# Two inverse square roots of row statistics computed by GpSimd instead of VectorE, with a new order of steps

## The diff under test

The variance is aggregated on VectorE as before (`moments`). For stream 1's front (T_l.1) and stream 0's quantisation (A_la.0), GpSimd then makes variance plus epsilon, the seed and three Newton rounds, each instruction on the columns of both row tiles (`roots`), and VectorE waits for it where the root is used. The other roots stay on VectorE. The lists of steps of all five queues are ordered anew.

```diff
+            def moments(b):
+                after(seen["rows", b])
+                for j in range(NT):
+                    last = V.bn_aggr(mv[b][:, j, :], st[b][:, j, :])
+                    if j < NT - 1:
+                        link(last)
+                last.then_inc(mv_dve, 1)
+                after()
...
             def statistics_rms(b):
+                if b == 0:
+                    moments(b)
+                    dve.wait_ge(mv_dve, 2)
+                    return
                 variances(b, 1.0 + 1e-6, 1e-11)
                 seen["seed", b] = seed(rB[b][:, 0, :], rB[b][:, 1, :])
...
-                statistics(b, 1.0, 1e-5)
+                if b:
+                    moments(b)
+                else:
+                    statistics(b, 1.0, 1e-5)
 
             def norm_h(b):
-                after(seen["scales", b])
+                if b:
+                    dve.wait_ge(root_pool, 1)
+                else:
+                    after(seen["scales", b])
...
+                if b == 0:
+                    marks = [less_mean(j) for j in range(NT)]
+                    for j in range(NT):
+                        after(marks[j])
+                        largest(j)
+                    dve.wait_ge(root_pool, 2)
+                    after()
+                else:
+                    ready = seen["seed", b]
...
+            def roots(b):
+                w, y, t, half = (rB[b][:, r, :] for r in range(4))
+                k, eps = (1.0, 1e-5) if b else (1.0 + 1e-6, 1e-11)
+                pool.wait_ge(mv_dve, 1 if b else 2)
+                link(G.tensor_scalar(half, mv[b][:, :, 1], -0.5 * k, -0.5 * eps, ALU.mult, ALU.add))
+                then(G.tensor_scalar(w, mv[b][:, :, 1], k, eps, ALU.mult, ALU.add))
+                then(G.tensor_scalar(y.bitcast(i32), w.bitcast(i32), -0.5, RSQRT_SEED, ALU.mult, ALU.add))
+                for n in range(3):
+                    then(G.tensor_tensor(t, y, y, ALU.mult))
+                    then(G.tensor_tensor(t, t, half, ALU.mult))
+                    then(G.tensor_scalar(t, t, 1.0, 1.5, ALU.mult, ALU.add))
+                    last = G.tensor_tensor(y, y, t, ALU.mult)
+                    if n < 2:
+                        then(last)
+                last.then_inc(root_pool, 1)
```

Of the new order, the parts around the two roots (VectorE and GpSimd), the loads, and the last steps:

```diff
 SP
-        T_in.0 WL.0.0 T_in.1 WL.0.1 WL.0.2 WL.0.3 ...
+        T_in.0 T_in.1 WL.0.0 WL.0.1 WL.0.2 WL.0.3 ...
 DVE
-        ... SC.0.2 SC.0.3 WA.2.1 SC.0.4 WA.2.3 T_l.1 T_ln.1 SC.0.5 ...
+        ... SC.0.3 T_l.1 SC.0.4 WA.2.1 SC.0.5 T_ln.1 WA.2.3 SC.0.6 ...
-        ... YQ.0.1 SC.1.2 A_la.0 A_l.0 SC.1.3 SC.1.4 GU.0.0.0 ...
+        ... YQ.0.1 A_la.0 SC.1.2 A_l.0 SC.1.3 SC.1.4 GU.0.0.0 ...
-        ... OUT.0.0 OUT.0.1 H.1.0 ... H.1.7 OUT.1.0 OUT.1.1
+        ... H.1.7 OUT.0.0 OUT.0.1 OUT.1.0 OUT.1.1
 POOL
-        ... WT.1.2 WT.1.3 MB.0.10 MB.0.11 MB.0.12 MB.0.13 ...
+        ... MB.0.10 MB.0.11 T_l.1 MB.0.12 WT.1.2 MB.0.13 ...
-        ... MB.1.7 MB.1.8 ...
+        ... MB.1.7 A_la.0 MB.1.8 ...
 PE
-        ... Y2.0.6 Y2.0.7 H.1.0 H.1.1 H.1.2 Y2.1.0 ...
+        ... H.1.7 Y2.1.5 Y2.0.7 Y2.1.6 Y2.1.7
```

More of the change, by code:

```diff
@@ L25 @@
     SP: """
[L26 to L29, removed]
+        T_in.0 T_in.1 WL.0.0 WL.0.1 WL.0.2 WL.0.3 WL.1.0 WL.1.1 WL.1.2 BR.0 BB.0.2 BB.0.3 WL.1.3 WL.2.0 WL.2.1 WL.2.2 WL.2.3 BR.1 BB.1.0 WL.3.0 BB.1.1 WL.3.1
@@ L30 @@
+        BB.1.2 WL.3.2 WL.3.3 TAB WO BB.1.3 WI WL.4.0 WL.4.1 WL.4.2 WL.4.3 LOOKUP H.0.0 H.0.1 H.0.2 H.0.3 H.0.4 H.0.5 H.0.6 Y2.0.0 Y2.0.1 Y2.0.2 Y2.0.3 Y2.0.4
+        Y2.0.5 H.1.0 Y2.1.0 Y2.1.1 Y2.1.2 H.1.1 H.1.2 H.1.3 Y2.1.3 H.1.4 Y2.1.4 Y2.1.5 Y2.1.6 H.1.5 H.1.6 Y2.1.7 H.0.7 H.1.7 OUT.0.0 OUT.0.1 Y2.0.6 OUT.1.0
+        Y2.0.7 OUT.1.1
         """,
     PE: """
-        T_s.0.0 T_s.0.1 T_s.0.2 T_s.0.3 T_v.0 T_e.0.0 T_e.0.1 T_e.0.2 T_e.0.3 T_h.0.0 T_h.0.1 T_v.1 T_s.1.0 T_s.1.1 F_z.0.0 F_z.0.1 T_s.1.2 F_p.0 F_d.0.0 F_b.0
@@ L33 @@
[L33 to L40, removed]
@@ L41 @@
-        Y2.1.0 H.1.3 H.1.4 Y2.1.1 H.1.5 Y2.1.2 H.1.6 Y2.1.3 H.1.7 Y2.1.4 Y2.1.5 Y2.1.6 Y2.1.7
+        T_s.0.0 T_s.0.1 T_s.0.2 T_s.0.3 T_v.0 T_e.0.0 T_e.0.1 T_e.0.2 T_e.0.3 T_h.0.0 T_h.0.1 T_s.1.0 T_v.1 T_s.1.1 F_z.0.0 F_z.0.1 T_s.1.2 F_p.0 F_b.0 F_d.0.0
+        WM.0 T_s.1.3 BB.0.0 BB.0.1 C.0.0 F_d.0.1 BB.0.2 T_e.1.0 T_e.1.1 T_e.1.2 BB.0.3 T_e.1.3 C.0.1 T_h.1.0 SUM.0.0 C.0.2 WM.1 T_h.1.1 SUM.0.1 SUM.0.2 C.0.3
+        SUM.0.3 C.0.4 SUM.0.4 F_z.1.0 F_z.1.1 C.0.5 F_p.1 SUM.0.5 C.0.6 F_b.1 F_d.1.0 C.0.7 SUM.0.6 C.0.8 WM.2 SUM.0.7 F_d.1.1 C.0.9 SUM.0.8 C.0.10 SUM.0.9
@@ new lines @@
+        SUM.0.10 C.0.11 SUM.0.11 C.0.12 C.0.13 SUM.0.12 C.0.14 SUM.0.13 C.0.15 C.1.0 SUM.0.14 SUM.0.15 C.1.1 SUM.1.0 C.1.2 SUM.1.1 A_t.0.0 A_t.0.1 GU.0.0.0
+        C.1.3 SUM.1.2 GU.0.0.1 GU.0.0.2 C.1.4 GU.0.0.3 C.1.5 SUM.1.3 SUM.1.4 GU.0.1.0 GU.0.1.1 C.1.6 SUM.1.5 GU.0.1.2 GU.0.1.3 C.1.7 SUM.1.6 Qp.0.0.0 C.1.8
+        SUM.1.7 C.1.9 Qp.0.0.1 SUM.1.8 Dn.0.0 C.1.10 Qp.0.1.0 SUM.1.9 C.1.11 Qp.0.1.1 Dn.0.1 C.1.12 SUM.1.10 C.1.13 SUM.1.11 C.1.14 SUM.1.12 SUM.1.13 C.1.15
+        SUM.1.14 X_t.0.0 X_t.0.1 SUM.1.15 KV.0.0 A_t.1.0 KV.0.1 GU.1.0.0 Qt.0.0 A_t.1.1 GU.1.0.1 GU.1.0.2 GU.1.0.3 Qt.0.1 GU.1.1.0 A1.0 GU.1.1.1 Qp.1.0.0 WF
@@ L42 @@
+        O.0.0 GU.1.1.2 GU.1.1.3 Qp.1.0.1 O.0.1 Dn.1.0 Qp.1.1.0 LOOKUP Qp.1.1.1 X2_t.0.0 X2_t.0.1 Dn.1.1 H.0.0 H.0.1 H.0.2 X_t.1.0 X_t.1.1 H.0.3 KV.1.0 KV.1.1
+        Qt.1.0 Y2.0.0 Qt.1.1 H.0.4 A1.1 H.0.5 Y2.0.1 O.1.0 O.1.1 Y2.0.2 H.0.6 Y2.0.3 H.0.7 Y2.0.4 X2_t.1.0 X2_t.1.1 Y2.0.5 H.1.0 H.1.1 H.1.2 Y2.1.0 H.1.3 Y2.1.1
+        Y2.1.2 H.1.4 H.1.5 H.1.6 Y2.1.3 Y2.0.6 Y2.1.4 H.1.7 Y2.1.5 Y2.0.7 Y2.1.6 Y2.1.7
         """,
     ACT: """
-        T_s.0.0 T_s.0.1 T_s.0.2 T_s.0.3 T_v.0 T_e.0.0 T_e.0.1 T_e.0.2 CO T_e.0.3 WA.0.0 T_h.0.0 T_h.0.1 T_v.1 T_s.1.0 F_z.0.0 F_z.0.1 WA.0.2 T_s.1.1 F_p.0
@@ L45 @@
[L45 to L52, removed]
@@ L53 @@
-        H.0.2 KV.1.0 KV.1.1 H.0.3 H.0.4 H.0.5 H.0.6 H.0.7 X2_t.1.0 X2_t.1.1 H.1.0 H.1.1 H.1.2 H.1.3 H.1.4 H.1.5 H.1.6 H.1.7
+        T_s.0.0 T_s.0.1 T_s.0.2 T_s.0.3 T_v.0 T_e.0.0 T_e.0.1 CO T_e.0.2 T_e.0.3 T_h.0.0 T_h.0.1 T_v.1 WA.0.0 T_s.1.0 F_z.0.0 F_z.0.1 T_s.1.1 WA.0.2 T_s.1.2
+        F_p.0 F_b.0 F_d.0.0 F_e.0.0 WA.1.0 BB.0.0 T_s.1.3 BB.0.1 WT.0.0 BB.0.2 E.0.0 E.0.1 E.0.2 T_e.1.0 E.0.3 T_e.1.1 E.0.4 T_e.1.2 T_e.1.3 F_d.0.1 F_e.0.1
+        E.0.5 BB.0.3 E.0.6 WA.1.2 E.0.7 WT.0.1 WT.0.2 T_h.1.0 E.0.8 UD.0 T_h.1.1 E.0.9 E.0.10 WT.0.3 E.0.11 WT.1.0 WT.1.1 E.0.12 E.0.13 WA.2.0 E.0.14 E.0.15
@@ new lines @@
+        F_z.1.0 F_z.1.1 WT.1.2 E.0.16 E.0.17 WA.2.2 E.0.18 F_p.1 E.0.19 F_b.1 E.0.20 E.0.21 WT.1.3 E.0.22 E.0.23 F_d.1.0 WT.2.0 E.0.24 E.0.25 F_d.1.1 F_e.1.0
+        E.0.26 E.0.27 E.0.28 E.0.29 WT.2.1 E.0.30 E.0.31 E.1.0 WT.2.2 E.1.1 E.1.2 E.1.3 WT.2.3 E.1.4 E.1.5 WC.3.0 E.1.6 WC.3.1 UD.1 E.1.7 E.1.8 A_t.0.0 E.1.9
+        WC.3.2 E.1.10 E.1.11 GU.0.0.0 A_t.0.1 GU.0.0.1 E.1.12 E.1.13 E.1.14 E.1.15 GU.0.0.2 GU.0.0.3 GU.0.1.0 Gl.0.0 GU.0.1.1 E.1.16 E.1.17 E.1.18 E.1.19
+        GU.0.1.2 Qb.0.0 Qp.0.0.0 GU.0.1.3 E.1.20 E.1.21 Qp.0.0.1 E.1.22 Gl.0.1 E.1.23 E.1.24 Qb.0.1 E.1.25 Qp.0.1.0 Qp.0.1.1 E.1.26 E.1.27 E.1.28 WK.3.0 E.1.29
@@ L54 @@
+        WC.3.3 E.1.30 E.1.31 WK.3.1 WK.3.2 WK.3.3 X_t.0.0 X_t.0.1 WK.4.0 WK.4.1 KV.0.0 A_t.1.0 WK.4.2 KV.0.1 GU.1.0.0 A_t.1.1 GU.1.0.1 GU.1.0.2 GU.1.0.3 WK.4.3
+        GU.1.1.0 Gl.1.0 Qb.1.0 GU.1.1.1 Qp.1.0.0 GU.1.1.2 GU.1.1.3 LOOKUP Gl.1.1 Qp.1.0.1 Qb.1.1 Qp.1.1.0 Qp.1.1.1 X2_t.0.0 X2_t.0.1 H.0.0 H.0.1 X_t.1.0 X_t.1.1
+        KV.1.0 H.0.2 KV.1.1 H.0.3 H.0.4 H.0.5 H.0.6 H.0.7 X2_t.1.0 X2_t.1.1 H.1.0 H.1.1 H.1.2 H.1.3 H.1.4 H.1.5 H.1.6 H.1.7
         """,
     DVE: """
-        T_s.0.0 T_s.0.1 T_s.0.2 T_s.0.3 T_n.0.0 T_n.0.1 T_n.0.2 T_n.0.3 T_l.0 T_ln.0 T_s.1.0 WA.0.1 T_n.1.0 T_s.1.1 T_n.1.1 T_s.1.2 WA.0.3 T_n.1.2 WM.0 F_b.0
@@ L57 @@
[L57 to L60, removed]
@@ L61 @@
-        Qv.0.0 Qv.0.1 WN GU.1.1.1 WF GU.1.1.2 GU.1.1.3 Gl.1.1 LOOKUP O.0.0 O.0.1 X2a.0 X2.0 Dn.1.0 X2_t.0.0 X2_t.0.1 Dn.1.1 X1a.1 X1.1 H.0.0 KV.1.0 KP.1.0
-        KV.1.1 KP.1.1 A1.1 Qv.1.0 H.0.1 Qv.1.1 H.0.2 H.0.3 O.1.0 O.1.1 X2a.1 X2.1 H.0.4 H.0.5 H.0.6 H.0.7 X2_t.1.0 X2_t.1.1 OUT.0.0 OUT.0.1 H.1.0 H.1.1 H.1.2
-        H.1.3 H.1.4 H.1.5 H.1.6 H.1.7 OUT.1.0 OUT.1.1
+        T_s.0.0 T_s.0.1 T_s.0.2 T_s.0.3 T_n.0.0 T_n.0.1 T_n.0.2 T_n.0.3 T_l.0 T_s.1.0 T_ln.0 T_s.1.1 WA.0.1 T_n.1.0 T_n.1.1 T_s.1.2 WA.0.3 T_n.1.2 WM.0 F_b.0
@@ new lines @@
+        T_s.1.3 F_f.0.0 T_n.1.3 WA.1.1 SC.0.0 SC.0.1 F_f.0.1 SC.0.2 WA.1.3 WM.1 SC.0.3 T_l.1 SC.0.4 WA.2.1 SC.0.5 T_ln.1 WA.2.3 SC.0.6 SC.0.7 SC.0.8 SC.0.9
+        YQ.0.0 WM.2 SC.0.10 SC.0.11 F_b.1 SC.0.12 F_f.1.0 SC.0.13 SC.0.14 SC.0.15 SC.0.16 SC.1.0 SC.1.1 YQ.0.1 A_la.0 SC.1.2 A_l.0 SC.1.3 SC.1.4 GU.0.0.0
+        GU.0.0.1 SC.1.5 SC.1.6 GU.0.0.2 GU.0.0.3 GU.0.1.0 SC.1.7 Gl.0.0 GU.0.1.1 SC.1.8 GU.0.1.2 SC.1.9 GU.0.1.3 YQ.1.0 Gl.0.1 SC.1.10 SC.1.11 SC.1.12 Dn.0.0
+        SC.1.13 Dn.0.1 SC.1.14 SC.1.15 X1a.0 X1.0 SC.1.16 YQ.1.1 A_la.1 A_l.1 KV.0.0 KV.0.1 GU.1.0.0 KP.0.0 GU.1.0.1 GU.1.0.2 GU.1.0.3 KP.0.1 A1.0 WN Gl.1.0
@@ L64 @@
```

(26 more changed lines are left out.)

2 lines of the change are left out of this document (1 added, 1 removed).

## What the kernel has to compute

```python
h = tok(x)                                    # softmax over channels
h = h + scan(_layernorm(h))                   # selective scan; dt, B, C from projections
h = h + ffn(_layernorm(h))                    # bit-linear: rmsnorm, 8-bit rows, ternary weights
h = h + attn(_layernorm(h))
h = h + lookup_ffn(_layernorm(h))             # 512 -> 2048 -> 512

def _layernorm(x, axis=-1, eps=1e-05):
    m = jnp.mean(x, axis=axis, keepdims=True)
    v = jnp.var(x, axis=axis, keepdims=True)
    return (x - m) / jnp.sqrt(v + eps)

def rmsnorm(x):
    return x * jax.lax.rsqrt(jnp.mean(x * x, axis=-1, keepdims=True) + EPS)

def activation_quant(x):
    scale = 127.0 / jnp.clip(jnp.max(jnp.abs(x), axis=-1, keepdims=True), 1e-05, None)
    return jnp.clip(jnp.round(x * scale), -128, 127) / scale
```

## Baseline

| | |
|---|---|
| median of three runs | 362.07 us (361.83 to 363.34) |
| the profiled execution's own time | 363.35 us |
| its span (slowest core, core 0) | 361.5 us |
| spans of the cores | 357.7 to 361.5 us |
| mean granted TensorE clock, dies | 0.894 and 0.906 |
| TensorE matmul busy | 286.9 us (79%) |
| VectorE busy | 241.4 us (67%) |
| ScalarE busy | 237.3 us (66%) |
| GpSimd busy | 179.3 us (50%) |

### One profiled run, no edit

How to read it: one execution, slowest core, us unless ns; L and a number is a source line. 1 busy time by engine, 2 the same in 40 slices (tenths; PEclk the granted TensorE clock), 3 DMA queues, 4 the chain that set the end, 5 groups by cost and what they waited for, 6 DMA issues and landing times.

```text
span 361.5 us, 4395 instructions; the slowest of 8 cores (357.7 to 361.5 us)
## 1 busy us (share of the span) xinstructions
PE 286.9 (79%) x1472; PEld 195.5 (54%) x1472; DVE 241.4 (67%) x451; ACT 237.3 (66%) x395; POOL 179.3 (50%) x228
## 2 busy tenths in 40 slices
PE   6989854682884563697668489999989999999994
...
DVE  2313878899999999999999986484873143542011
ACT  1262699997889999899998968765645042134420
POOL 2000069994888688256967403617605762142231
...
DMA packets 6895, 34.21 MB, mean 95 GB/s; under 512 B 1062, under 2 KB 1594, under 8 KB 4054
## 3 DMA queue, kind: packets, MB, share of 16 engines
...
...
## 4 chain that ended last, share of the span: by engine, by line
PE 37%; DVE 10%; ACT 6%; issue 3%; POOL 3%; DVEq 0%; POOLq 0%
PE bank L750 8%; PE bank L727 8%; PE bank L675 6%; PE bank L628 4%; PE bank L688 4%; PE bank L708 3%; DVE sbuf L1135 2%; DVE sbuf L1128 2%; ACT L787 1%; POOL sbuf L1359 1%; PE bank L660 1%; PE bank L649 1%; PE bank L697 1%; DVE pm L1180 1%; ACT tbuf L901 1%
## 5 line engine op out<-in xcount | busy, mean ns | idle before, releaser
L1359 POOL TENSOR_TENSOR sbuf<-s1buf,sbuf 128x500 f32<-128x500 f32 x32 | 42.6, 1359 | 16.6 <-PE bank L600 16.3
L563 PE MATMUL bank<-bc,pick 96*128 96x250 bf16 x72 | 15.9, 313 | 31.5 <-DVE sbuf L1128 21.2
L600 PE MATMUL bank<-ident,sbuf 128*125 128x128 f32 x224 | 36.3, 317 | 2.4 <-DVE sbuf L1128 2.2
L1359 POOL TENSOR_TENSOR sbuf<-sbuf 128x500 f32<-128x500 f32 x24 | 35.0, 1482 | 4.9 <-PE bank L600 3.6
L1135 DVE TENSOR_TENSOR_SCAN sbuf<-bank,sbuf 128x1000 f32<-128x1000 f32 x16 | 35.8, 2235 | 2.1 <-ACT bank L884 1.6
L600 PEld LDWEIGHTS bank<-ident,sbuf 128*125 128x125 f32 x224 | 33.6, 228 | 5.3 <-DVE sbuf L1128 2.9
L1128 DVE TENSOR_TENSOR sbuf<-sbuf,bank 128x1000 f32<-128x1000 f32 x28 | 32.8, 1171 | 0.0
L563 PEld LDWEIGHTS bank<-bc,pick 96*128 96x128 bf16 x72 | 5.6, 104 | 39.9 <-DVE sbuf L1128 25.4
L961 ACT ACTIVATE tbuf<-tbuf 128x500 f32<-128x500 int16 x8 | 5.0, 620 | 32.1 <-POOL tbuf L1426 32.0
L1340 POOL TENSOR_SCALAR tbuf<-ident,rinv 128x128 f32<-128x128 f32 x4 | 3.4, 840 | 42.7 <-DVE rinv L1087 42.7
L1426 POOL TENSOR_TENSOR tbuf<-tbuf 128x500 f16<-128x500 f32 x8 | 9.1, 1134 | 22.7 <-DVE tbuf L1274 21.7
...
## 6 DMA issues: line engine op xcount, KB each, us to landing
...
```

The costliest lines, as they stand in the source:

```text
L563: last = mm(bank[n][:, k * SEQ:(k + 1) * SEQ], one_hot, bc[b][:, :], start=True, stop=True)
L600: last = mm(bank[YBANK][0:TK, col0:col0 + P], sx[b][slot + cc][:, k * SEQ + j * TK:k * SEQ + (j + 1) * TK], ident[:, :], is_transpose=True ...
L1359: G.tensor_tensor(sx[b][step % SLOTS].rearrange("p (s n) -> p s n", s=2), dtu[b][:, c, :].unsqueeze(1).to_broadcast([P, 2, SEQ]), bb[:, 2 ...
```

## A guess before measuring

VectorE was taken to bound the kernel before 210 us, TensorE from about 221 us. Removing 1.98 and 1.6 us (3.6 us), less 0.8 us for hand-overs, gave a 2.8 us gain: 359.3 us, range 356.6 to 362.8 us.

## On the chip

The kernel now needs 0.66% more time.

| | before | changed |
|---|---|---|
| median of six runs each | 361.88 us (360.96 to 363.34) | 364.93 us (361.99 to 365.77) |
| ratio, with its 95% interval | | 1.0066 (1.0034 to 1.0098) |
| spans of the cores in the profiled execution | 357.7 to 361.5 us | 358.8 to 363.3 us |
| mean granted TensorE clock of its cores | 0.888 to 0.910 | 0.848 to 0.852 on cores 0, 1, 6, 7; 0.895 to 0.900 on the others |
| VectorE busy, slowest core | 241.4 us | 238.7 us |

What follows compares the result with a forecast made beforehand.

Steps and rivals of the forecast that it cites:

- VectorE bounds the stretch up to 210 us: Before 210 us VectorE is the limit, so work dropped there starts the TensorE-bound rest, from about 221 us, earlier by as much.
- two roots less save it about 3.6 us: On VectorE, 1.98 us removed in stream 1's front and an estimated 1.6 us in stream 0's quantisation.
- the scan's products "need not come later": GpSimd, idle 5.77 and 7.46 us near both places, takes 4.2 us per root without delaying the scan's products.
- the new late orders "only permute a full engine": New orders of the late TensorE steps only rearrange a fully busy engine and count as nothing.
- hand-overs would take 0.8 us: Taken off the 3.6 us: ScalarE's hand-overs with TensorE and GpSimd's products end some waits VectorE's work ended before.
- The strongest way to the other side: GpSimd's roots or weight rounding late, VectorE waiting about 2 us at two hand-overs, late TensorE gap: about 364 us.
- the forecast gain: Whole kernel: expected 2.8 us faster, at 359.3 us; chance of faster by over 0.5% 0.63.

## Review

### Why the prediction was wrong

The main cause in short: moving the two roots did bring VectorE 2.5 us forward by 144 us, and the second root, put in front of two GpSimd products that the next scan needs, cost it all of that within one scan.

**That VectorE bounds the stretch up to 210 us, and that two roots less save it about 3.6 us: nearly right.** The quantisation's reciprocal came 2.5 us earlier (median of the cores, 145.2 to 142.6 us). Ahead of the second root the lead was 1.3 us (stream 1's first scan, 130.3 to 129.0 us), where 1.98 was forecast for the first root; the second added 1.2 where 1.6 was forecast. Part of what is missing is in the rows: the normalising of stream 1's front, 1.00 us before, took 1.85 to 3.07 us, as it now met GpSimd's weight rounding and products, and on most cores it waited 0.59 us for the root.

**That GpSimd's idle time means the scan's products "need not come later": this step failed, and it is the main cause.** The 7.46 us of idle time stood behind GpSimd's ninth and tenth product of stream 1, not ahead of them. The changed order puts the 4.2 us root in front of these two. The forecast also left out the load queue: the changed order issues the last B rows, which these two read, behind four other loads, and they land at 146 to 149 us. So on the slowest core the products start behind VectorE's quantisation at 148.3 us, and VectorE waits 2.33 us (1.75 to 3.02 over the cores) at its second scan from there; the scan that was 2.5 us early is followed by one that is 0.2 us late, and the last scan is 0.5 us late. With the load alone moved forward nothing came back (366.84 and 367.22 us, against 364.23 before): the products then ran beside VectorE's quantisation, where four two-column instructions took 0.98 to 1.08 us each instead of 0.14 to 0.23. With the load early and the products held back until the quantised rows were written, both costs were gone but for one scan of 3.15 us instead of 2.24, and the kernel took 363.10 us against 365.40 for the changed one on the same chip: ratios to before of 0.9996 and 1.0048. That is 2.3 us, and the whole of the measured loss in the kernel's time there. It came from the cores at the lower mean clock, which are the slowest (362.9 to 360.95 us); the others gained 0.4 us and stayed 1 us behind before. With the late steps back in the old order as well, such cores were 0.4 us ahead of before, on another chip.

The Trainium skill, page "SBUF — State Buffer", section "Who interferes with whom", says that VectorE and GpSimd share a port pair as an exclusive lock, that a VectorE instruction with two SBUF inputs meets a GpSimd instruction that reads SBUF, and that the second to issue blocks until the first is done. The traces agree: two inputs, 0.16 us alone and 0.98 to 1.08 us beside products of 1.12 us; the reciprocal with its one input, 0.17 us in both. By that rule the price of GpSimd's work is set by what VectorE issues beside it, which the forecast's sum did not hold. One tensor input was no protection by itself: a TENSOR_SCALAR took 1.08 us instead of 0.23 in the same place, and two others with constants beside it 1.15 and 1.09 us instead of 0.26 and 0.17 with the new order and both roots on VectorE.

**That the new late orders "only permute a full engine" and count as nothing: failed.** The new order makes the inverse norms of stream 0's attention later on VectorE. On cores at full clock TensorE waits 0.36 us for them, and on some of these the granted clock then falls from full to half for about 3 us; from stream 1's first gate matmul to the end it takes 128.7 or 130.4 us instead of 128.49. The late order alone, on the kernel before, made it slower by a ratio of 1.0036 (1.0016 to 1.0056). In the old late order neither wait nor fall shows, on any core. How much of the changed kernel's own time this step took was not measured by itself: its slowest cores, at the lower clock until past the key-value product, don't show the 0.36 us wait.

**That hand-overs would take 0.8 us:** a flat sum in place of a look at what stood ahead of the two uses. On the slowest core VectorE waited 0.59 us at the first and 2.33 us behind the second.

**The strongest way to the other side, 364 us by GpSimd being late and a gap opening on TensorE: this is near what happened.** It named waits of about 2 us at GpSimd's hand-overs and a late gap on TensorE, but for the root or weight rounding; the costly wait was for the products. All outcomes slower by over 0.5% had a chance of 0.12. That the number comes so close to the measured 364.93 us is in part luck, since some of the 3 us goes with cores at the lower clock.

The new order is not neutral without the roots on GpSimd either: with both roots left on VectorE it took a ratio of 1.0182, since the first root's small instructions then ran beside GpSimd for 8.3 us instead of 1.98. And the roots alone, with the old order, took 1.0105: the first root was 2.80 us late for its use. That the change itself brings cores to the lower mean clock (0.85) is not shown: on one chip they were 22 of 48 for the changed kernel and 52 of 136 for the one before, and at either clock the change costs 1.4 us of span. On the first chip only the changed kernel's clocks are known for all runs: its two executions without such a core took 361.99 and 363.42 us, the other four 364.84 to 365.77, so that how much of its 3 us came from them is open. With the load early, the products held back and the late steps in the old order, the ratio was 0.9989 (0.9957 to 1.0022), so the forecast gain did not come even then; on full-clock cores it was only 0.4 us ahead of before, and why is open too.
